# Convolutions 0 and 1 also store their result feature-major, and the next convolution loads its destination operand from there

## What was changed

Convolutions 0 and 1 store their result a second time, as it stands in `hT` (128 features x 512 edges), in a table of 128 x 50,176. Convolutions 1 and 2 load the destination operand from that table, so TensorE does not turn it; instead VectorE sets the columns to zero that do not begin a segment, by a product with the mask compared to zero, ahead of the destination scan. The stored rows are no longer masked, and ScalarE instead of VectorE copies them out of PSUM. `hT` has four buffers instead of two.

```diff
-        conv_pass(nc, a, c, e, r, t, bank, 1, t.h1, t.h1, e.src_at_end, True, t.h2, e.is_start)
-        conv_pass(nc, a, c, e, r, t, bank, 2, t.h2, t.h2, e.src_at_start, False, t.x1, e.is_end)
+        conv_pass(nc, a, c, e, r, t, bank, 1, t.h1, t.h1T, e.src_at_end, True, t.h2, t.h2T)
+        conv_pass(nc, a, c, e, r, t, bank, 2, t.h2, t.h2T, e.src_at_start, False, t.x1, None)
...
+def columns_of(table, g):
+    return table[:, bass.ds(g * GROUP, GROUP)]
...
 sync:
-                            wait_alone(sp, S["passed"], S["turned"], g - 3)
-                            sp.dma_start(tiles(own_rows[s][:, :]), group_rows(own_table, 0, at(g))).then_inc(S["own_in"][s], 16)
+                            wait_alone(sp, S["passed"], S["own_masked"], g - 3)
+                            sp.dma_start(own_rows[s][:, :], columns_of(own_table, at(g))).then_inc(S["own_in"][s], 16)
...
+                    g = live(i, 3)
+                    if g is not None and not last_layer:
+                        s = (u - 3) % 4
+                        wait_alone(sp, S["passed"], S["h"], g + 1)
+                        sp.dma_start(columns_of(out_columns, at(g)), hT[s][:, :]).then_inc(S["columns_out"][s], 16)
...
 tensor:
-                        pe.wait_ge(S["own_in"][u], landed(g, u, 4, 16 * TILES if first_layer else 16))
-                        wait_from(pe, S["own_done"], g)
                         wait_from(pe, S["src_done"], g)
-                        transpose_tiles(pe, b_src, src_rows[u], c)
-                        transpose_tiles(pe, b_own, own_rows[u], c).then_inc(S["turned"], 1)
+                        if first_layer:
+                            pe.wait_ge(S["own_in"][u], landed(g, u, 4, 16 * TILES))
+                            wait_from(pe, S["own_done"], g)
+                            transpose_tiles(pe, b_own, own_rows[u], c)
+                        transpose_tiles(pe, b_src, src_rows[u], c).then_inc(S["turned"], 1)
...
 scalar:
+                    g = live(i, 2)
+                    if g is not None and not last_layer:
+                        s = (u - 2) % 4
+                        act.wait_ge(S["h_turned"], g + 1)
+                        if not isinstance(g, int) or g >= 4:
+                            act.wait_ge(S["stored"][s], landed(g - 4, s, 4, 16))
+                        act.copy(rows[s][:, :], b_rows[:, :]).then_inc(S["rows"], 1)
...
 vector:
-                        dve.wait_ge(S["turned"], g + 1)
+                        wait_alone(dve, S["passed"], S["own_in"][u], landed(g, u, 4, 16))
+                        wait_from(dve, S["own_done"], g - 1)
+                        dve.scalar_tensor_tensor(masked[s][:, :], mask[u][:, :], 0.0, own_rows[u][:, :],
+                                                 ALU.is_equal, ALU.mult).then_inc(S["own_masked"], 1)
+                        dve.wait_ge(S["own_masked"], g + 1)
...
-                        dve.tensor_tensor_scan(ownT[s][:, flow], mask[u][:, flow], b_own[:, flow], carried,
+                        dve.tensor_tensor_scan(ownT[s][:, flow], mask[u][:, flow], masked[s][:, flow], carried,
                                                ALU.mult, ALU.add).then_inc(S["own_done"], 1)
...
-                        dve.wait_ge(S["h_turned"], g + 1)
-                        if not isinstance(g, int) or g >= 4:
-                            wait_alone(dve, S["passed"], S["stored"][s], landed(g - 4, s, 4, 16))
-
-                        dve.tensor_tensor(tiles(rows[s][:, :]), tiles(b_rows[:, :]),
-                                          over_features(place_mask[:, bass.ds(at(g) * TILES, TILES)], D),
-                                          ALU.mult).then_inc(S["rows"], 1)
```

More of the change, by code:

```diff
@@ L176, in build @@
         t.place = dram("t_place", [ROWS, 4])
+        t.h1T, t.h2T = (dram(f"t_{n}", [P, ROWS]) for n in ("h1T", "h2T"))
         bank = [ctx.enter_context(nc.psum_tensor(f"bank{n}", [P, GROUP], F32)) for n in range(8)]
@@ L182, in build @@
         node_space(nc, a, c, e, t, bank)
-        conv_pass(nc, a, c, e, r, t, bank, 0, a["x"], a["x"], e.src, False, t.h1, e.is_end)
+        conv_pass(nc, a, c, e, r, t, bank, 0, a["x"], a["x"], e.src, False, t.h1, t.h1T)
         edge_scalars(nc, a, c, e, r, bank)
-        conv_pass(nc, a, c, e, r, t, bank, 1, t.h1, t.h1, e.src_at_end, True, t.h2, e.is_start)
-        conv_pass(nc, a, c, e, r, t, bank, 2, t.h2, t.h2, e.src_at_start, False, t.x1, e.is_end)
+        conv_pass(nc, a, c, e, r, t, bank, 1, t.h1, t.h1T, e.src_at_end, True, t.h2, t.h2T)
+        conv_pass(nc, a, c, e, r, t, bank, 2, t.h2, t.h2T, e.src_at_start, False, t.x1, None)
         attention_pass(nc, c, e, r, bank, t.x1, t.x2)
@@ L948, in _, with conv_pass @@
                 dve.tensor_tensor(e.norm2[:, :], own[0][:, :], weighted_src[:, :], ALU.mult)
-def conv_pass(nc, a, c, e, r, t, bank, l, src_table, own_table, src_rows_at, backward, out_table, place_mask):
+def columns_of(table, g):
+    return table[:, bass.ds(g * GROUP, GROUP)]
+def conv_pass(nc, a, c, e, r, t, bank, l, src_table, own_table, src_rows_at, backward, out_table, out_columns):
     first_layer, last_layer = l == 0, l == LAYERS - 1
@@ L963, in conv_pass @@
         S = named_semaphores(nc, ctx, f"conv{l}", "staged own_staged turned src_done own_done phi_hid phi_act msg summed mean psi_hid "
-                             "psi_act conv conv_act h h_turned rows residual stats moments spread root plain scale shift",
-                             four_slots="gathered own_in mask_in inv_in x_in place_in stored")
+                             "psi_act conv conv_act h h_turned rows residual own_masked stats moments spread root plain scale shift",
+                             four_slots="gathered own_in mask_in inv_in x_in place_in stored columns_out")
         def sb(name, shape, dt=F32, slots=2):
@@ L975, in conv_pass @@
         place_col = COLS - CONV_TILES
-        srcT, ownT, phi0, phi1, psi0, psi1, total, mean, convT, hT = (
-            sb(n, [P, GROUP]) for n in "srcT ownT phi0 phi1 psi0 psi1 total mean convT hT".split())
+        srcT, ownT, phi0, phi1, psi0, psi1, total, mean, convT, masked = (
+            sb(n, [P, GROUP]) for n in "srcT ownT phi0 phi1 psi0 psi1 total mean convT masked".split())
+        hT = sb("hT", [P, GROUP], slots=4)
         phi, psi = list(zip(phi0, phi1)), list(zip(psi0, psi1))
@@ L1009, in _ @@
                     sp.wait_ge(S["stored"][s], 16 * groups_of_slot(s))
+                    if not last_layer:
+                        sp.wait_ge(S["columns_out"][s], 16 * groups_of_slot(s))
             @block.gpsimd
@@ L1079, in step @@
                     if g is not None:
-                        s = u % 2
                         pe.wait_ge(S["conv_act"] if last_layer else S["h"], g + 1)
                         wait_from(pe, S["residual"] if last_layer else S["rows"], g)
-                        transpose_tiles(pe, b_rows, convT[s] if last_layer else hT[s], c).then_inc(S["h_turned"], 1)
+                        transpose_tiles(pe, b_rows, convT[u % 2] if last_layer else hT[(u - 2) % 4], c)\
+                            .then_inc(S["h_turned"], 1)
                     g = live(i, 0)
@@ L1162, in step @@
                         act.wait_ge(S["conv"], g + 1)
-                        wait_from(act, S["h_turned"], g - 1)
+                        wait_from(act, S["h_turned"] if last_layer else S["h"], g - 1)
                         act.activation(convT[s][:, :], b_conv[:, :], ACT.Identity if last_layer else ACT.Relu,
@@ L1208, in step @@
                     if g is not None and not last_layer:
-                        s = (u - 1) % 2
+                        s, s4 = (u - 1) % 2, (u - 1) % 4
                         dve.wait_ge(S["conv_act"], g + 1)
-                        wait_from(dve, S["h_turned"], g - 1)
+                        wait_from(dve, S["h_turned"], g - 3)
+                        if not isinstance(g, int) or g >= 4:
+                            wait_alone(dve, S["passed"], S["columns_out"][s4], landed(g - 4, s4, 4, 16))
                         if first_layer:
-                            dve.scalar_tensor_tensor(hT[s][:, :], b_proj[:, :], c.proj_b[:, :], convT[s][:, :],
+                            dve.scalar_tensor_tensor(hT[s4][:, :], b_proj[:, :], c.proj_b[:, :], convT[s][:, :],
                                                      ALU.add, ALU.add).then_inc(S["h"], 1)
                         else:
[L1216 to L1219, removed]
-                        dve.wait_ge(S["h_turned"], g + 1)
-                        if not isinstance(g, int) or g >= 4:
-                            wait_alone(dve, S["passed"], S["stored"][s], landed(g - 4, s, 4, 16))
-                        dve.tensor_tensor(tiles(rows[s][:, :]), tiles(b_rows[:, :]),
-                                          over_features(place_mask[:, bass.ds(at(g) * TILES, TILES)], D),
-                                          ALU.mult).then_inc(S["rows"], 1)
```

(3 more changed lines are left out.)

## The program it belongs to

```python
def conv(h, l):
    x_i = h[dst]
    x_j = h[src]
    m = mlp(jnp.concatenate([x_i, x_j - x_i], axis=1), phi_w1[l], phi_b1[l], phi_w2[l], phi_b2[l])
    agg = jax.ops.segment_sum(m, dst, num_segments=n) / deg
    return mlp(agg, psi_w1[l], psi_b1[l], psi_w2[l], psi_b2[l])
pr = x @ proj_w + proj_b
h = relu(conv(x, 0)) + pr
h = relu(conv(h, 1)) + h
return conv(h, 2)
```

## Where the time went without the edit

| quantity | value |
| --- | --- |
| median of 3 runs | 10,020.49 us (10,006.95 to 10,032.23) |
| span of the profiled execution | 10,016.3 us |
| busy over the span: PE, DVE, ACT, POOL | 74%, 63%, 44%, 63% |
| convolution 0, 2000 to 2200 us: busy PE, DVE, ACT, POOL | 180.16, 50.35, 70.05, 148.09 us |
| convolution 1, 3200 to 3400 us: busy PE, DVE, ACT, POOL | 189.04, 76.21, 71.24, 81.07 us |
| convolution 2, 4000 to 4200 us: busy PE, DVE, ACT, POOL | 189.93, 104.75, 102.98, 139.59 us |
| granted TensorE clock in these three stretches | 0.98, 1.00, 1.00 |

### One profiled run, no edit

One profiled execution on the slowest core, in us unless ns is written; L12 is line 12 of the kernel. 1 busy time (PEld: TensorE's weight loads), 2 busy tenths in 40 slices (PEclk: granted clock), 3 DMA queues, 4 the chain that ended last, 5 costly groups with the idle time before them and its releaser, 6 DMA issues. The chain is left out here.

```text
span 10016.3 us, 138515 instructions
## 1 busy us (share of the span) xinstructions
PE 7451.4 (74%) x26703; PEld 4230.8 (42%) x26703; DVE 6311.1 (63%) x17950; ACT 4440.0 (44%) x9220; POOL 6278.3 (63%) x6994
## 2 busy tenths in 40 slices
PE   4555558888899998999899999978876767732222
PEld 3445544444344444444366666643333334421111
DVE  5777752222233334555499999988888889954444
ACT  3666653333333334544434444437753357721111
POOL 5777777777644445666655555547656557666666
PEclk7666669999999999999976766669976579965555
DMA  3333433333333333444422222228865578843332
GB/s 82 96 98 98 103 91 96 94 94 93 92 105 104 105 107 103 128 126 122 118 57 60 59 61 59 60 63 206 210 166 137 135 191 249 247 115 89 87 87 71
DMA packets 1741796, 1117.98 MB, mean 112 GB/s; under 512 B 311023, under 2 KB 1635564, under 8 KB 1741676
## 3 DMA queue, kind: packets, MB, share of 16 engines
q1 hardware_dynamic: 1573596, 853.37, 30.8%
q0 software_dynamic: 163072, 261.99, 10.8%
q10 hardware_dynamic: 5008, 1.32, 0.1%
HBM read 737.93 MB, written 387.86 MB: 112 GB/s over the span
## 5 line engine op out<-in xcount | busy, mean ns | idle before, releaser
L1201 DVE TENSOR_TENSOR_SCAN conv_total<-conv_mask,conv_total,bank 128x512 f32<-128x512 bf16 x291 | 372.3, 1279 | 1765.5 <-PE bank L1105 1049.1
L1381 PE MATMUL bank<-ident,gcn_summed 128*128 128x128 f32 (+1 forms) x1568 | 330.0, 349 | 1237.1 <-DVE gcn_summed L1531 1236.8
L1351 POOL DMA_INDIRECT gcn_src_rows<-t_x,gcn_at_src x784 | 818.8, 1044 | 333.2 <-issue 189.4
L1020 POOL DMA_INDIRECT conv_src_rows<-t_h,conv_at_src x784 | 748.6, 955 | 343.7 <-issue 194.1
L1481 ACT ACTIVATE gcn_y<-bank,gcn_b 64x512 f32<-64x512 f32 (+1 forms) x392 | 268.4, 685 | 1453.5 <-PE bank L1419 1453.5
L1381 PEld LDWEIGHTS bank<-ident,gcn_summed 128*128 128x128 f32 (+1 forms) x1568 | 206.5, 164 | 1577.9 <-issue 1322.0
L1150 ACT ACTIVATE conv_phi<-bank,phi_b 128x512 f32<-128x512 f32 x588 | 404.1, 687 | 786.5 <-PE bank L1092 786.5
L690 PE MATMUL bank<-wskip,node_x1T 128*128 128x128 f32 x784 | 304.0, 491 | 530.9 <-ACT node_x1T L720 530.9
L1076 PE MATMUL bank<-conv_mean,psi_w 128*128 128x512 f32 x1176 | 587.1, 623 | 85.9 <-DVE conv_mean L1206 84.9
L1091 PE MATMUL bank<-conv_srcT,w_src 128*128 128x512 f32 x1176 | 616.4, 606 | 18.8 <-issue 12.4
L1092 PE MATMUL bank<-conv_ownT,w_own 128*128 128x512 f32 x1176 | 603.3, 595 | 0.0
(11 more groups left out here) (321 smaller groups left out, 21006.2 us busy)
## 6 DMA issues: line engine op xcount, KB each, us to landing
conv_inv<-inv_count SPq DMA_DIRECT2D x294, 256.0 KB
t_h<-node_h_rows SPq DMA_DIRECT2D x196, 256.0 KB
t_x<-node_x_rows SPq DMA_DIRECT2D x196, 256.0 KB, 3.8
t_h<-conv_rows SPq DMA_DIRECT2D x196, 256.0 KB
conv_own_rows<-t_h SPq DMA_DIRECT2D x196, 256.0 KB, 3.6
gcn_own_rows<-t_x SPq DMA_DIRECT2D x196, 256.0 KB
gcn_n_rows<-t_x SPq DMA_DIRECT2D x196, 256.0 KB
gcn_res_rows<-t_x SPq DMA_DIRECT2D x196, 256.0 KB, 3.4
```

Of the source, the lines that this page charges most:

```text
L1020: pool.indirect_dma_start(rows_[:, j * D:(j + 1) * D], None, table[:, :], bass.IndirectOffsetOnAxis(ap=index[:, j:j + 1], axis=0))\
L1351: pool.indirect_dma_start(src_rows[s][:, j * wide:(j + 1) * wide], None, table[:, :], bass.IndirectOffsetOnAxis(ap=at_src[s][:, j:j + 1], ...
L1381: last = pe.transpose(b_agg[0:wide, j * P:(j + 1) * P], summed[s][:, j * wide:(j + 1) * wide], c.ident[:, :])
```

## Expected

It took GpSimd's fetches to pace convolution 0 and the chain through VectorE's destination scan to phi to delay convolutions 1 and 2; +20 and +69 us gave 10,110 us, range 10,050 to 10,170 us.

## Measured

Run time stayed within half a per cent, up by 0.25%.

The changed kernel takes 10,043.33 us (10,033.77 to 10,070.37, 8 runs) against 10,021.19 us (8 runs) before: the ratio is 1.0025, interval [1.0014, 1.0036]. It is slower by about 22 us. The profiled execution is the longest of the eight, 10,070.37 us.

The account below looks back on a forecast made before the run.

Parts of the forecast that it names:

- TensorE's transposes bring nothing: Convolution 1: the four removed destination transposes, 0.60 us, lie where TensorE waits for the mean, so the group gets no shorter.
- the delay of the scan: Convolution 1, VectorE: masking product 0.69 us comes, row copy 0.68 us goes; destination scan and phi come 0.1 to 0.35 us later.
- the stage at +20 us: Convolution 1: the later destination scan delays the phi matmuls, about +20 us for 98 groups.
- convolution 2 at +69 us: Convolution 2: the product comes and no row copy leaves VectorE; 98 groups x 0.7 us is about +69 us.
- the delay of phi, 0.7 us: Convolution 2: product and dependent start end the scan about 0.9 us later; at most 0.23 us spare, phi about 0.7 us later.
- nothing outside the two stages: Rest of kernel: ScalarE's row copies fall in idle time, feature-major stores and loads wait for nothing that comes last; no term.
- convolution 0, it said, should not move: Convolution 0: GpSimd's nine row fetches, about 0.95 us each, pace a group of about 12.4 us; no change.

## Looking back

### Why the prediction was right in direction and wrong in size

**The main cause.** The change puts a masking product of 0.68 to 0.69 us on VectorE, with a dependent start of 0.20 to 0.23 us for the scan behind it, between the last work of one group and the destination scan of the next, and phi on TensorE has to wait for that scan. With the row copy already off VectorE, this product alone, reading turned rows out of PSUM, lengthened convolution 1 from 1051.8 to 1118.2 us, 66.4 us or 0.68 us a group. With the product moved into VectorE's idle time and everything else of the change kept, the usual distance between neighbouring groups of convolution 1 came back from 11.57 to 10.84 us. Taking the row copy off the same place gives 36.7 us back in convolution 1 (1088.5 to 1051.8 us when only that was done). The difference, 29.7 us, is near the 30.8 us by which that stage grew. In convolution 2 no copy was there to take away, and the stage still grew by only 29.9 us.

**Right: TensorE's transposes bring nothing.** The prediction held that they lie in a gap that the mean ends. With four transposes put back into every group the two stages moved by 0.5 us or less.

**Right in mechanism, and somewhat too small: convolution 1.** The prediction set the product that comes against the row copy that goes, put the delay of the scan at 0.1 to 0.35 us a group and the stage at +20 us. The usual distance between groups went from 11.24 to 11.57 us, the stage up by 30.8 us.

**Wrong: convolution 2 at +69 us.** The step that failed took the delay of phi, 0.7 us, times 98 groups for the growth of the stage. That holds only if TensorE's chain sets the pace of the stage before, and it did not. GpSimd's eight fetches and their index copies take 11.45 us in most groups and 11.65 us in the mean (4000 to 4950 us), while TensorE needs 10.84 us and 11.33 us in every fourth group, where the loop turns, about 10.96 us in the mean. Groups of TensorE, 4000 to 4950 us, kernel before (busy us, mean ns; idle before, and what ended it):

```profile
L1091 PE MATMUL bank<-conv_srcT,w_src 128*128 128x512 f32 x329 | 169.6, 597 | 2.1 <-issue 1.9 <-DVE conv_ownT L1182 0.2
...
L545 PE MATMUL bank<-ident,conv_src_rows 128*128 128x128 f32 x332 | 52.8, 282 | 52.4 <-DMA conv_src_rows<-t_h,conv_at_src 51.9
```

and the changed kernel:

```profile
L1106 PE MATMUL bank<-conv_srcT,w_src 128*128 128x512 f32 x322 | 172.5, 617 | 53.8 <-DVE conv_ownT L1208 53.8
...
L546 PE MATMUL bank<-ident,conv_src_rows 128*128 128x128 f32 x324 | 48.6, 273 | 0.0
```

In these 950 us, which hold 83 groups before and 81 after, 52 us of waiting for fetched rows went and 54 us of waiting for the scan came. In the stretch that the prediction read, near the start of the stage, fetches made earlier still lay ready, so that this limit showed in none of its groups; the first long wait for rows stands at 4237 us. With GpSimd relieved of half its fetches the kernel before lost 44.4 us of convolution 2 and the changed kernel none, and the two then differ by 74.4 us in that stage, close to the 69 us forecast. The term was thus right over TensorE's own pace, and 44.4 us of it had been lost before the change already: 74.4 - 44.4 = 30.0 us.

The clock fell behind some of these waits. In convolution 2 of the kernel before TensorE waited seventeen times for more than 1.6 us for source rows; behind six of these waits the next matmuls were slower. Timeline of the kernel before:

```profile
4250.35 0.66 PE L545 MATMUL bank<-ident,conv_src_rows 128*128 128x128 f32 x4 [3.01 <-DMA conv_src_rows<-t_h,conv_at_src]
...
4251.30 3.56 PE L1076 MATMUL bank<-conv_mean,psi_w 128*128 128x512 f32 x4
```

The same four psi matmuls take 1.98 us at full clock, and the granted clock between 4252 and 4255 us was 0.56. Busy time in stretches of convolution 2 (engines, granted clock, DMA share, GB/s), before and then after:

```profile
4200.00:4400.00 200.00, 182.10 (x544) 85.83 (x543) 98.14 (x266) 95.49 (x187) 138.06 (x172) 0.97 0.45 123
...
4600.00:4800.00 200.00, 178.94 (x549) 84.34 (x548) 99.14 (x273) 96.81 (x189) 138.23 (x172) 0.99 0.46 124
```

```profile
4200.00:4400.00 200.00, 172.94 (x477) 77.39 (x478) 108.29 (x289) 94.17 (x188) 140.21 (x170) 1.00 0.46 122
...
4600.00:4800.00 200.00, 172.86 (x478) 77.31 (x477) 108.45 (x289) 94.10 (x188) 140.21 (x170) 1.00 0.45 122
```

In the changed kernel TensorE waits a little in every group, and the granted clock stays at 1.00, which is 2.4 GHz. Before, it waited seldom and long, and behind six of the waits the clock fell to 1.2 GHz. The Trainium skill's "TensorE: Matmul & The Clock Gate", section "HAM oscillation", describes a wait for data after which the next work starts at the low clock; the trace agrees, with 3.56 us for 1.98 us behind the wait of 3.01 us, though behind eleven waits of 1.65 to 2.61 us nothing slowed down. That the low clock lengthened the stage is not shown, since GpSimd set its pace.

**Wrong: nothing outside the two stages.** The prediction put everything else at nothing; convolution 0, it said, should not move. The two stages grow by 60.7 us together, which alone would have given about 10,082 us, inside the range of 10,050 to 10,170 us, but the medians differ by 22 us: some 39 us are missing elsewhere. Part of them can lie in convolution 0. It took 1191 to 1197 us in three other kernels with the changed kernel's convolution 0, and 1208 to 1211 us in the kernel before and the three others without the second table; but the profiled execution of the changed kernel took 1213.0 us there. The profiles differ in the ninth fetch of a group (`conv_place`), 0.944 to 1.004 us in the mean in the three short ones and 1.08 to 1.14 us in the five long ones. That fetch in convolution 0 (count, us in all, mean ns, idle before), in the kernel before and in the changed kernel with the product moved:

```profile
L1039 POOL DMA_INDIRECT conv_place<-t_place,conv_at_place x97 | 105.8, 1091 | 29.6 <-issue 29.6
```

```profile
L1053 POOL DMA_INDIRECT conv_place<-t_place,conv_at_place x96 | 90.6, 944 | 29.3 <-issue 29.3
```

It is long where it begins inside VectorE's mean, as in the pair of lines in the last section. So GpSimd does set the pace there, as the prediction said, but VectorE can lengthen its fetches. Whether the change makes the short kind of execution more frequent is not shown.

**Open: the rest of the sum.** The part behind the last message scan of convolution 2, whose instructions the change does not touch, lasted between 5026 and 5068 us in eight profiles, without a cause that these runs show. In the changed kernel with the transposes put back, whose median is 10,040.03 us, convolution 0 was 15.0 us and this part 23.1 us shorter than in the kernel before, which together is about what is missing; that is one execution. With the product and the moved row copy, but without the feature-major tables, the kernel was 55 us slower than the kernel before on the same chip, nearly the 57.9 us of its two stages. So the missing time may go with the tables; this is argued from two chips and not shown.

### What to carry to other kernels

An engine that is ahead of another in a few groups can do so on work that was prepared earlier: look for the stage's pace over the whole stage, by the step of each engine's own work and by the waits summed over it, before a delay on one chain is multiplied by the number of groups. A short operation that is taken off one place of a serial engine and put into another is priced by what waits for the next instruction behind it, not by busy time: here 0.68 us cost 0.68 us a group in one place, and the same product in VectorE's idle time cost convolution 1 next to nothing (1053.3 us with it, 1051.8 us in the kernel with the row copy alone moved). In convolution 2 the same move lengthened fetches of GpSimd, which had no time to spare, and the stage took 26 us longer than with the product in its old place. Work removed from the busiest engine brings nothing where that engine then waits for the same event.

### What the runs showed of the hardware

A fetch by index on GpSimd, 0.94 us otherwise, took longer when it began inside a VectorE instruction that reads two operands from SBUF. In convolution 0 of the kernel before it met the mean:

```profile
2324.44 0.69 DVE L1206 TENSOR_TENSOR conv_mean<-conv_total,conv_inv 128x512 f32<-128x512 f32 x1 [0.20 <-DVE conv_total L1201]
2324.72 1.22 POOL L1039 DMA_INDIRECT conv_place<-t_place,conv_at_place  x1 [0.30 <-issue]
```

With the product moved behind the scan, the fetch that began at 3203.68, 0.15 us inside the scan of two SBUF operands, ended at 3205.58, 0.18 us after the product behind that scan. A scan of the same length that takes its second operand from PSUM left the fetch that began 0.77 us inside it at 0.96 us in the kernel with only the row copy moved. The Trainium skill's "SBUF — State Buffer", section "SBUF: two separate sides", says that VectorE and GpSimd share one pair of ports and that, where a VectorE instruction has two SBUF inputs, the one that comes second waits for the whole instruction of the other; the trace agrees with the 1.90 us of that fetch. It does not show VectorE waiting for a fetch: in the changed kernel with the transposes put back, a scan of two SBUF operands that began at 3202.62 and a fetch that began at 3202.64 took their usual 1.28 and 0.96 us.

The destination scan took 1.28 us with its operand in PSUM and 1.28 us with it in SBUF.
